# Last FFN layer in one PSUM bank, and a new order of the steady steps

## What was changed

The two rows of L4 are accumulated in the two halves of one bank, the only start flag being on the first matmul of the first row; `l4_ready` is counted once per block; one VectorE operation scales both rows. Of the 27 bank uses of a block, number 25 is L4, and 24 and 26 are not used. ORDER is replaced by another order of the same steps, with y once instead of twice.

```diff
 ORDER = steps("""
-    ... (the list of before is in the kernel above)
+    g.0 S.2 i.1 L1.0 lt+ a1.0 L1.1 p.0 f.0 g.1 lc+ Q.0+ L1.2 s.2 L1.3 a1.1 L1.4 l.0 S.3 e.1 a1.2 p.1 l.1 l.2 l.3 D.0
+    L1.5 l.4 l.5 h.0 S.4 l.6 L1.6 f.1 l.7 a1.3 g.2 a1.4 S.5 i.2 f.2 g.3 w2.0 f.3 L1.7 K+ h.1 g.4 s.3 f.4 h.2 PV.0
+    h.3 i.3 PV.1 L2.0 S.6 g.5 f.5 D.1 L2.1 L2.2 g.6 i.4 q.0+ kw+ a1.5 D.2 a1.6 f.6 g.7 p.2 L2.3 f.7 S.7 s.4 i.5 L2.4
+    h.4 m.2 L2.5 L2.6 a1.7 w2.1 p.3 L2.7 h.5 Q.1+ PV.2 PV.3 L3.0 h.6 w2.2 h.7 nh.0 L3.1 k+ m.3 L3.2 a2.0 e.2 p.4 s.5
+    w2.3 e.3 a2.1 L3.3 b2.0 a2.2 m.4 m.5 b2.1 b2.2 e.4 PV.4 PV.5 b2.3 e.5 b2.4 s.6 nm.0 b2.5 lx+ b2.6 a2.3 m.6 b2.7
+    a2.4 w2.4 To.0 s.7 a2.5 a2.6 L3.4 i.6 m.7 w2.5 w2.6 D.3 L3.5 w2.7 p.5 a2.7 st+ O.0 b3.0 i.7 D.4 nh.1 mv e.6 e.7
+    b3.1 b3.2 L3.6 nm.1 p.6 q.1+ a3.0 nh.2 kr.0+ PV.6 PV.7 a3.1 V+ w3.0 To.1 b3.3 w3.1 L3.7 S.0+ b3.4 D.5 o.0 a3.2
+    b3.5 p.7 n2.0 kr.1+ O.1 to.0 nm.2 nh.3 a3.3 D.6 a3.4 b3.6 L4.0 a3.5 qw+ nm.3 w3.2 v+ D.7 b3.7 s.0+ to.1 a3.6
+    L4.1 o.1 w3.3 sy qr.0+ n2.1 S.1+ L4.2 a3.7 i.0+ rx+ X2.0 qr.1+ m.0+ lr+ z.0 x2.0 X2.1 L4.3 z.1 x2.1 y s.1+ e.0+
+    m.1+
 """)
@@
-        FFN_USES = 3 * KF + 1 + ROWS
+        FFN_USES = 3 * KF + 3
-        L2_USE, L3_USE, SKIPPED_USE, L4_USE = KF, 2 * KF, 3 * KF, 3 * KF + 1
+        L2_USE, L3_USE, L4_USE = KF, 2 * KF, 3 * KF + 1
@@ before_ffn
-            elif u < SKIPPED_USE:
-                wait(eng, l3_sum, KF * j + (u - L3_USE + 1))
-            elif u == SKIPPED_USE:
-                wait(eng, l3_sum, KF * j + KF)
+            elif u == L4_USE:
+                wait(eng, y_scaled, j + 1)
             else:
-                wait(eng, y_scaled, ROWS * j + (u - L4_USE + 1))
+                unused = 3 if u >= 3 * KF else 0
+                wait(eng, l3_sum, KF * j + (u - unused - L3_USE + 1))
@@ VectorE, y
-                        dve.tensor_tensor(y[:, k], ffn[use][:, 0:E], s3_tg[:], ALU.mult)\
+                        dve.tensor_tensor(y[:], ffn[ffn_bank(L4_USE)][:].rearrange("p (b e) -> p b e", b=ROWS),
+                                          s3_tg[:].unsqueeze(1).broadcast_to([P, ROWS, E]), ALU.mult)\
                             .then_inc(y_scaled, 1)
@@ TensorE, L4
-                                for b in range(ROWS):
-                                    before_ffn(pe, j, L4_USE + b)
+                                before_ffn(pe, j, L4_USE)
-                                    dst = ffn[ffn_bank(L4_USE + b)][:, 0:E]
+                                    dst = ffn[ffn_bank(L4_USE)][:, b * E:(b + 1) * E]
-                                                  start=kt == 0 and i == 0, stop=kt == KF - 1 and i == 1)
-                                    if kt == KF - 1:
-                                        last.then_inc(l4_ready, 1)
+                                                  start=kt == 0 and i == 0 and b == 0,
+                                                  stop=kt == KF - 1 and i == 1 and b == ROWS - 1)
+                            if k == KF // 2 - 1:
+                                last.then_inc(l4_ready, 1)
```

More of the change, by code:

```diff
@@ L532, in body @@
                     if kind == "z" and ffn_on:
-                        wait(pool, y_scaled, ROWS * j + k + 1)
+                        wait(pool, y_scaled, j + 1)
                         wait(pool, x1_moved, 16 * (j + 1))
@@ L724, in body @@
                     if kind == "y" and ffn_on:
-                        use = ffn_bank(L4_USE + k)
-                        wait(dve, l4_ready, ROWS * j + k + 1)
+                        wait(dve, l4_ready, j + 1)
                         wait(dve, y_stored, 16 * j)
-                        dve.tensor_tensor(y[:, k], ffn[use][:, 0:E], s3_tg[:], ALU.mult)\
+                        dve.tensor_tensor(y[:], ffn[ffn_bank(L4_USE)][:].rearrange("p (b e) -> p b e", b=ROWS),
+                                          s3_tg[:].unsqueeze(1).broadcast_to([P, ROWS, E]), ALU.mult)\
                             .then_inc(y_scaled, 1)
@@ L854, in body @@
                         if k == 0:
-                            wait(act, l4_ready, ROWS * j)
+                            wait(act, l4_ready, j)
                         act.activation(ha_hi[:, k], full[:, k % 4], ACT.Copy).then_inc(l1_hi, 1)
```

## The program it belongs to

```python
x = x + tanh(g_xattn) * attention(layernorm(x), ctx, ctx)      # 16 heads, causal softmax, @ Wo.T + bo
h = silu(tlin(n, w1, s1)) * tlin(n, w2, s2)                    # n = layernorm(x); 256 -> 1024  (L1)
h = gelu(tlin(h, h1, sh1))                                     # 1024 -> 1024                   (L2)
h = gelu(tlin(h, h2, sh2))                                     # 1024 -> 1024                   (L3)
x = x + tanh(g_ffn) * tlin(h, w3, s3)                          # 1024 -> 256                    (L4)
# tlin(x, w, s) = (x @ w.T) * s
```

## Baseline

| | |
|---|---|
| time, median of 3 | 1784.91 us (1781.97 to 1786.03) |
| span of the profiled execution | 1781.2 us |
| TensorE matmul busy | 1721.5 us (97%) |
| VectorE, ScalarE, GpSimd busy | 1319.0, 1310.2, 1098.3 us |
| chain that ended last, TensorE's share | 92% |
| bank sums (L661), mean of one | 688 ns |

### One profiled run, no edit

The page is one execution under the profiler, slowest core; times in us unless marked ns, Lnnn a source line. Parts: engine busy times, 40 slices in busy tenths (PEclk is TensorE's granted clock), DMA queues, the critical chain, the costliest instruction groups (busy, mean ns, idle before and its releaser), DMA issues.

```text
span 1781.2 us, 39684 instructions
## 1 busy us (share of the span) xinstructions
PE 1721.5 (97%) x11078; PEld 1471.0 (83%) x11078; DVE 1319.0 (74%) x2803; ACT 1310.2 (74%) x3022; POOL 1098.3 (62%) x1647
## 2 busy tenths in 40 slices
PE   4599999999999999999999999999999999999998
PEld 3488888888888888888888888888888888888886
DVE  4877777777777777777777778777787777777763
ACT  3778777778777778777777777777777777777773
POOL 3567656667656667656657655656755656765652
PEclk7699999999999999999999999999999999999999
DMA  8644444444444544444544444444344454444420
GB/s 298 202 121 112 121 130 135 141 131 113 115 135 130 147 132 114 114 132 131 142 143 111 118 127 135 137 141 115 115 123 135 135 141 121 115 124 130 118 60 7
DMA packets 362523, 229.29 MB, mean 129 GB/s; under 512 B 274688, under 2 KB 332288, under 8 KB 360960
## 3 DMA queue, kind: packets, MB, share of 16 engines
q1 hardware_dynamic: 360336, 217.14, 43.4%
q10 hardware_dynamic: 2160, 11.81, 1.7%
HBM read 113.53 MB, written 41.94 MB: 87 GB/s over the span
## 4 chain that ended last, share of the span: by engine, by line
PE 92%; issue 2%; DMA 1%; DVE 1%; ACT 1%; POOL 1%; SPq 1%; POOLq 0%; ACTq 0%; DVEq 0%
PE ffn L984 71%; PE work L924 13%; PE s_bank L959 3%; PE pv L975 3%; PE work L1064 2%; SPq L357 0%; DMA q_saved<-q_parts 0%; DMA aw<-in_attn_w 0%; DMA xT<-in_x_T 0%; POOL hb L516 0%; ACT probs L824 0%; SPq L361 0%; DMA k_saved<-k_parts 0%; DVE full L654 0%; POOL ha L511 0%
## 5 line engine op out<-in xcount | busy, mean ns | idle before, releaser
L984 PE MATMUL ffn<-hb,W 128*128 128x512 f32 x2048 | 504.3, 399 | 1.3 <-POOL hb L516 1.3
L661 DVE TENSOR_REDUCE full<-ffn 128x256 f32<-128x512 f32 x512 | 349.5, 688 | 180.1 <-PE ffn L984 175.7
L984 PE MATMUL ffn<-ha,W 128*128 128x512 f32 x2048 | 479.9, 391 | 1.2 <-POOL ha L511 1.2
L984 PEld LDWEIGHTS ffn<-ha,W 128*128 128x128 f32 x2048 | 378.0, 188 | 80.9 <-POOL ha L511 2.4
L984 PEld LDWEIGHTS ffn<-hb,W 128*128 128x128 f32 x2048 | 375.2, 188 | 82.1 <-POOL hb L516 8.8
L824 ACT ACTIVATE probs<-probs,exp_bias 128x128 f32<-128x128 f32 x1024 | 320.3, 390 | 42.6 <-POOL exp_bias L479 41.5
L471 POOL TENSOR_TENSOR p_parts<-probs,p_parts 128x512 f16<-128x512 f32 x256 | 299.1, 1168 | 20.5
L984 PE MATMUL ffn<-x2T_hi,W 128*128 128x256 f32 x1024 | 260.2, 290 | 1.0 <-DVE x2T_lo L757 0.5
L516 POOL TENSOR_TENSOR hb<-full,hb 128x256 fp32r<-128x256 f32 x256 | 187.8, 739 | 112.4 <-ACT full L842 104.8
L984 PE MATMUL ffn<-x2T_lo,W 128*128 128x256 f32 x1024 | 254.3, 284 | 0.0
L842 ACT ACTIVATE full<-full,cols 128x256 f32<-128x256 f32 x512 | 253.2, 494 | 0.0
(11 more groups left out here) (86 smaller groups left out, 2432.5 us busy)
## 6 DMA issues: line engine op xcount, KB each, us to landing
k<-k_saved SPq DMA_DIRECT2D x256, 128.0 KB, 2.7
q<-q_saved SPq DMA_DIRECT2D x256, 128.0 KB, 2.7
k_saved<-k_parts SPq DMA_DIRECT2D x32, 512.0 KB, 2.9
q_saved<-q_parts SPq DMA_DIRECT2D x32, 512.0 KB, 2.9
wnat<-in_ffn_w ACTq DMA_DIRECT2D x11, 1024.0 KB, 6.4
xT<-in_x_T SPq DMA_DIRECT2D x32, 256.0 KB, 3.3
cT<-in_ctx_T SPq DMA_DIRECT2D x32, 256.0 KB, 3.4
x_in<-in_x SPq DMA_DIRECT2D x32, 256.0 KB, 3.6
```

The costliest lines, as they stand in the source:

```text
L661: dve.tensor_reduce(full[:, m % 4], src[:].rearrange("p (a t) -> p t a", a=2), AX_X, ALU.add).then_inc(done, 1)
L984: return pe.matmul(dst, w, h, **flags)
```

## Measured

Slower: a run takes 11.4% more time than it did.

The changed kernel takes 1986.53 us (median of 4 runs, 1985.24 to 1989.49) against 1785.39 us, a ratio of 1.1136 with a 95% interval of 1.1121 to 1.115: 201 us more, against 8 us less forecast. The span of the profiled execution is 1987.3 us.

A forecast was written before the change was run, and what follows sets the result against it. The prediction took TensorE to bound the steady part. From 1784.9 us it subtracted 15 us for the L4.0 wait and added 7 us for smaller waits coming back, giving 1777 us, range 1766 to 1793.

The forecast's parts named there:

- only waits hidden inside TensorE's busy time can go: TensorE, steady part: busy 399.01 of 400 us at full clock, and the change removes no matmul, so only hidden waits can go.
- the first step of L4 (L4.0) waits until the bank of L3.7 is summed: TensorE, L3.7 to L4.0: only O.1 stands between, and the next work starts after 1.23 us instead of 0.75, 0.48 us lost.
- 15 us go with the wait: TensorE, about 31 blocks: 0.48 us saved in each, 31 x 0.48 = 15 us, all on its path.
- The 0.41 us of idle time: TensorE, last attention block: the same wait was said to show as 0.41 us idle, with that very reduction as releaser.
- half of the 15 us comes back as smaller waits: TensorE under the new order: smaller waits were expected to take back half of the 15 us, counted as 7 us.
- the way from X2.1 to L1.0: TensorE, X2.1 to L1.0: one L4 and one score step replace two L4 steps; some 1.5 us now cover 1.3 us.
- the step To.1: VectorE: n2.0 now comes before nh.3, which holds To.1 if GpSimd's reciprocal root is late.
- strongest way to a slower kernel: x2T_lo of row 1 and To.1 each 0.4 us late per block: 25 us against 15 saved, near 1795 us; slower 0.25.
- the joined scaling saves almost nothing: VectorE, scaling of L4: VectorE is not the limit, and L1.1 starts some 1.2 us after L4.3, so almost nothing saved.
- the tail stays: End of the kernel: nothing of size changes there.

## Review

### Why the prediction was wrong

**The main cause.** In the new order ScalarE does the first gelu pair of L2 (a2.0) ahead of an exp that is ready (e.2), and takes exps and gelus in turn in a finer mix. Both delay the last gelu, whose low part, made by GpSimd, the first tile of L3 needs. With this stretch of ScalarE's order alone, put into the kernel before, the time was 1969.84 us (one run), 187 us more, where the whole change cost 201; with it taken out of the changed kernel (and GpSimd's subtractions with it) the time was 1807.05 us, 179 of the 201 us back. In one block, TensorE went from the attention product PV.2 to the end of L3's fourth step in 14.4 us instead of 7.9. The 24 us that stayed when ScalarE and GpSimd were put back are a smaller cause, read from the trace as VectorE's new order, which writes the biases of the exps later; no run shows that.

**What it consists of.** Two more table loads a block: exp and gelu are in different tables, and each change costs 1.28 us on ScalarE (247 loads against 185). With only these loads added to the kernel before, the time was 1905.91 us, 123 us more. With a2.0 ahead of e.2 as well it was 187 us more: a2.0 holds up e.2 until VectorE has summed the first bank, so the stretch starts later (ScalarE idles 3.38 us there in a block of the changed kernel). Right after these waits TensorE's granted clock is at its lower level: 211 us at 1.2 GHz over the span (0.053 x 1987.3 / 0.5) against 53 us, which at half speed is an estimate of 79 us of the loss; by it the other 122 us are waits.

The Trainium skill, page "ScalarE: Activation LUTs", section "Table sets: the hidden batching unit", says to do all calls of one table set before going to the next. The trace agrees: with exps and gelus in a finer mix 185 loads became 247. The Trainium skill, page "ScalarE: Activation LUTs", section "What ACT_TABLE_LOAD costs", states 1283 ns for a load and about 2.66 us for a switch with its drain. The load agrees, at a mean of 1283 ns; the switch does not: from the end of a gelu (939.86 + 0.49) to the start of the next exp (941.67) are 1.32 us, and the measurement decides.

**That only waits hidden inside TensorE's busy time can go.** True of the kernel before, but read as if nothing could be added. TensorE at 399 of 400 us busy does not say how close the others are behind it. Before, GpSimd's last low part of hb was ready at 964.67 (five from 960.74 in 3.93 us), and L3.0's eighth matmul, the one that reads it, was due at 963.08 + 7 x 0.235 = 964.73: about 0.06 us to spare. So a delay of ScalarE in that stretch reaches TensorE: with 2.57 us of loads more in a block, the blocks that kept full clock took 2.8 us longer.

**That the first step of L4 (L4.0) waits until the bank of L3.7 is summed, and that 15 us go with the wait.** The wait was there and went, but the term was mis-sized. With the shared bank alone L4.0 started 0.73 us after O.1 and not 1.23, and the kernel gained 2.4 us. TensorE came sooner to X2.1, the transpose of the second row, and waited there for a chain out of O.1 that got only 0.2 us shorter. (The 0.41 us of idle time that the prediction quotes for the last block is that of the weight loads; the matmuls there show none.)

**That half of the 15 us comes back as smaller waits, with the way from X2.1 to L1.0 and the step To.1 as the risks.** This is the step that failed. It looked for new waits at only two places of TensorE's order. Neither cost anything: in the changed kernel L1.0 followed the score step ahead of it after 0.24 us, and To.1 came 1.82 us after V's first matmul, 1.81 before. ScalarE's list was not compared, so the exps and gelus that changed places, and the 1.28 us loads between them, were not in the sum; this order of ScalarE cost 187 us by itself. The prediction's strongest way to a slower kernel, two steps that come 0.4 us late in every block, ended at 1795 us for the same reason.

**That the joined scaling saves almost nothing and the tail stays.** Right: one scaling takes 0.69 us where two took 0.76, and from the last block's X2.1 (the second half of the four transposes from 1934.37) to the end are 52.7 us, against 52.6 before.

### What to carry to other kernels

When a change gives several engines a new order, write the order out engine by engine and compare each list, also of engines that are 74% busy: on ScalarE count the changes between functions of different tables, and look for a ready step behind one that waits. Then ask how late each product may come to the busiest engine; at 0.06 us to spare, an engine with a quarter of its time idle is on the path. And a wait taken off the critical engine is worth only the distance to its next wait, here 2.4 us where 15 were counted.

### What the hardware showed that was not expected

Short waits cost TensorE twice. In the kernel with two more loads, L3.0's matmuls came about 0.8 us apart, with no idle stretch longer than 0.34 us, and TensorE was 64 to 76% busy in each us from 968 to 973; yet right after it, with full work again, the granted clock was 0.50 for 3.4 us, and 1.6 us were lost. These waits stood in every block, but the lower level followed in only 18 of some 25. In the changed kernel the stretches at the lower level were 3.4 to 6.8 us long. With two waits of 0.2 us in a block (the changed kernel with ScalarE and GpSimd put back), the clock stayed at full. The Trainium skill, page "TensorE: Matmul & The Clock Gate", section "Terms", puts the penalty at the throttled time times one minus the granted share, so half here; the trace agrees, with 0.47 us lost for each us.
